# Half-height softened products, reordered attention openings and an early weight load in a two-layer decoder kernel

## What was changed

In the experts, the softmax parts are laid out in four copies instead of three (64 rows instead of 48), the weights `move` of gate stand in rows 0 to 63 and those of up in rows 64 to 127, and `softT` holds the same values in both halves. The softened products of an odd step open its sum instead of closing it and follow directly on those of the even step ahead. The mover's products have 128 columns (both halves at once) and two terms instead of three. In the first attention's opening, chunks are rotated, turned and loaded one by one. The feed-forward stage loads its weights in chunks of 1024 instead of 2048 columns, in five buffers instead of three, and then loads the causal attention's weights into the same buffer. The pair stage takes them from there, sums those of keys and values on ACT, clears its key buffers in eight pieces during the first two turns, and does the memory values' two steps earlier in a turn and the memory norm's statistics later.

```diff
-    R = 2 * 3 * GE
+    R = 2 * 4 * GE
+    M = 2 * R
@@ experts, ACT
-                act.activation(softT[j][0:R, h * 1024:(h + 1) * 1024],
-                               ps_m[h][0:R, :].bitcast(BF16), ACT.Copy).then_inc(softT_ready.sem, 1)
+                for n in range(2):
+                    act.activation(softT[j][rows(n), h * 1024:(h + 1) * 1024],
+                                   ps_m[h][0:R, :].bitcast(BF16), ACT.Copy).then_inc(softT_ready.sem, 1)
@@ experts, POOL
-            for j in range(2):
-                pool.memset(move[j][:, :, :], 0.0).then_inc(padded, 1)
-                pool.memset(softT[j][:, :], 0.0).then_inc(padded, 1)
@@ experts, PE: mover_rows
-                    terms = [(wh, wh), (wh, wlo), (wlo, wh)]
                     for k in range(KB):
-                        for n, (a, b) in enumerate(terms):
-                            mm = pe.matmul(ps_m[h][0:R, 0:w], part(a[j], "mover")[:, k, :], part(b[j], kind)[:, k, 0:w],
-                                           start=(k == 0 and n == 0), stop=(k == KB - 1 and n == 2))
+                        for n, term in enumerate((wh, wlo)):
+                            mm = pe.matmul(ps_m[h][0:M, 0:w], part(wh[j], "mover")[:, k, :], part(term[j], kind)[:, k, 0:w],
+                                           start=(k == 0 and n == 0), stop=(k == KB - 1 and n == 1))
@@ experts, PE: up_soft and up
+            def soft_first(n):
+                return n >= 2 and n % 2 == 1
...
+                first = soft_first(n)
+                if first:
+                    pe.wait_ge(raw_done.sem, raw_done.at(n - 2))
                 for h, ps in enumerate((ps_g, ps_u)):
-                    mm = pe.matmul(ps[n % 2][:, :], move[j][:, h, b * P:(b + 1) * P], softT[j][:, q * TW:(q + 1) * TW],
-                                   start=False, stop=True)
-                mm.then_inc(up_done.sem, 1)
+                    mm = pe.matmul(ps[n % 2][:, :], move[j][rows(h), b * P:(b + 1) * P], softT[j][rows(h), q * TW:(q + 1) * TW],
+                                   start=first, stop=not first)
+                if not first:
+                    mm.then_inc(up_done.sem, 1)
...
-                up_soft(c, q, b, j)
+                if not soft_first(n):
+                    up_soft(c, q, b, j)
+                if n >= 2 and n % 2 == 0:
+                    up_soft(*BLOCKS[n + 1], j)
@@ first attention, POOL (SP, ACT and DVE likewise)
-            for g in range(4):
-                if g:
-                    turned_low(0, 2 * g - 2)
-                    turned_low(0, 2 * g - 1)
-                if g == 1:
-                    angles(1)
-                front(0, g, 0)
+            for c in range(6):
+                front_chunk(0, c, 0)
+                turned_low(0, c)
+            angles(1)
@@ feed-forward
-    CW, BUFS = 2048, 3
+    CW, BUFS = 1024, 5
...
+            sp.wait_ge(signed, len(chunks))
+            at = 0
+            for src in next_weights:
+                sp.dma_start(fr.ahead[:, at:at + src.shape[1]], src).then_inc(fr.ahead_loaded, 16)
+                at += src.shape[1]
@@ pair stage, SP
-            for src, a, n, sem in zip((w_q, w_k, w_v, w_o), starts, sizes, w_loaded):
-                sp.dma_start(W[:, a:a + n], src).then_inc(sem, 16)
@@ pair stage, POOL
-            mcore.clear(pool)
...
+                    if isinstance(t, int) and t in (0, 1):
+                        mcore.clear(pool, t, g)
@@ pair stage, ACT
                         mcore.high_part(act, m, g)
+                    if g == 2 and live(m + 1):
+                        memory_values(m + 1, o)
                     if has_c and not mcore.alone(m):
                         mcore.exponentials(act, *following(m, g, p))
...
-                    if g == 2:
-                        if live(m + 1):
-                            memory_values(m + 1, o)
+            act.wait_ge(fr.ahead_loaded, 64)
+            for k in (1, 2):
+                a, b = starts[k], starts[k + 1]
+                act.activation(Wi[:, a:b], W[:, a:b], ACT.Abs, accum_out=wsum[:, k:k + 1]).then_inc(wsummed, 1)
             turn(-2, 0)
@@ pair stage, DVE
                     if g == 3:
-                        if live(m + 1):
-                            memory_values(m + 1, o)
+                        if live(m - 2):
+                            mln.statistics(dve, m - 2)
...
-                    if g == 2 and live(m - 2):
-                        mln.statistics(dve, m - 2)
+                    if g == 2 and live(m + 1):
+                        memory_values(m + 1, o)
...
-            for k, (a, size) in list(enumerate(zip(starts, sizes)))[0:3]:
-                dve.wait_ge(w_loaded[k], 16)
-                dve.tensor_reduce(wsum[:, k:k + 1], W[:, a:a + size], AX.X, ALU.add, apply_absolute_value=True).then_inc(wsummed, 1)
+            dve.wait_ge(fr.ahead_loaded, 64)
+            dve.tensor_reduce(wsum[:, 0:1], W[:, 0:sizes[0]], AX.X, ALU.add, apply_absolute_value=True).then_inc(wsummed, 1)
```

More of the change, by code:

```diff
@@ L269, in stage_ffn @@
         sd = fr.sb("f_sd", [P, HB, D], BF16, st)
-        wstage = [fr.sb(f"f_wstage{j}", [P, CW], F32, st) for j in range(BUFS)]
+        wstage = [fr.ahead[:, j * CW:(j + 1) * CW] for j in range(BUFS)]
         ln = LayerNorm(fr, st, "f")
@@ L503, in _ @@
                         high_part(q - 1, HB - 1)
-                    if q == 0 and b + 4 < len(chunks):
-                        sign(b + 4)
+                    if q == 0:
+                        for c in range(b + 4, b + 5) if b < 12 else range(2 * b - 8, 2 * b - 6):
+                            sign(c)
                     for at, step in ((2, integers), (5, copy_q), (5, copy_inverse)):
@@ L702, in wait_low, with rows @@
                 eng.wait_ge(xTl_pool.sem, xTl_pool.at(s - s // 4))
+        def rows(h):
+            return slice(h * R, (h + 1) * R)
         def number(c, q, b):
@@ L984, in soft_parts @@
                 wait(h)
-                for k in (0, 2):
+                for k in (0, 2, 3):
                     step(h, dve.tensor_copy(parts[:, :, k, :], exps))
@@ L1368, in context, with turn_chunk @@
                 sp.dma_start(cf[:, :], ctxT[s]).then_inc(ctx_loaded.sem, 16)
[L1370 to L1384, removed]
+            def turn_chunk(n, c, j):
+                r = c % 2
+                sp.wait_ge(t_low.sem, t_low.at(n, c + 1))
+                if c < QC:
+                    if late(n, 2):
+                        sp.wait_ge(scored.sem, scored.at(n - 2))
+                    out = kT[j][:, :, :, c, :].rearrange("p a h t -> p (a h) t")
+                else:
+                    if late(n, 1):
+                        sp.wait_ge(scored.sem, scored.at(n - 1, c - QC + 1))
+                    out = qT[:, c - QC, :, :, :].rearrange("p a h t -> p (a h) t")
+                sp.dma_start(out, rotp[r][:, :, :].rearrange("p a n -> p (a n)"), transpose=True).then_inc(t_done[r].sem, 16)
             def turn(s, p, start=None, last=False, last_x=False):
@@ L1391, in turn @@
                         wl.sync(sp, wlow, first_wo + 2 * g + 1, min(first_wo + 2 * g + 3, nchunks))
-                    if not last:
-                        turn_chunks(s + 1, g, 1 - p)
+                    if g and not last:
+                        turn_chunk(s + 1, 2 * g - 2, 1 - p)
+                        turn_chunk(s + 1, 2 * g - 1, 1 - p)
             sp.dma_start(posi[:, :, :].rearrange("p a s -> p (a s)"), positions).then_inc(loaded, 16)
@@ L1459, in front @@
             def front(n, g, j):
[L1460 to L1478, removed]
@@ L1612, in _ @@
             c_high_part(1, 1)
-            for g in range(4):
-                if g == 2:
[L1615 to L1619, removed]
-                    turned_high(0, 2 * g - 2)
-                    turned_high(0, 2 * g - 1)
-                chunk(0, 2 * g + 1, 0)
-                if g < 2:
-                    wl.scalar(act, 4 * g + 6, 4 * g + 8)
+            for c in range(8):
+                chunk(0, c, 0)
+                if c < 4:
+                    wl.scalar(act, 2 * c + 4, 2 * c + 5)
+                if 1 <= c < 7:
+                    turned_high(0, c - 1)
+                if c < 4:
+                    wl.scalar(act, 2 * c + 5, 2 * c + 6)
+            sine_part(1)
             turns(turn, act)
@@ L1741, in _ @@
             wl.vector(dve, wlow, 2, 4)
-            for g in range(4):
-                if g == 2:
-                    bound(1)
-                chunk(0, 2 * g, 0)
-                if g < 2:
-                    wl.vector(dve, wlow, 4 * g + 4, 4 * g + 6)
-                chunk(0, 2 * g + 1, 0)
-                if g < 2:
-                    wl.vector(dve, wlow, 4 * g + 6, 4 * g + 8)
+            for c in range(8):
+                chunk(0, c, 0)
+                if c < 4:
+                    wl.vector(dve, wlow, 2 * c + 4, 2 * c + 6)
+            bound(1)
             turns(turn, dve)
@@ L2738, in stage_pair @@
         oTl = fr.sb("c_oTl", [P, KB * P], BF16, st)
```

(21 more changed lines are left out.)

126 lines of the change are left out of this document (79 added, 47 removed).

## The program it belongs to

```python
x = _layernorm(x + _L0_attn_ref(x, ...))            # selective scan
x = _layernorm(x + _L0_xattn_ref(x, ctx_2048, ...)) # 16 heads, 4 key heads, keys from ctx and x
x = _layernorm(x + _L0_ffn_ref(x, W_g, W_u, W_d))   # sign(W) weights, int8 activations
x = _layernorm(x + _L1_attn_ref(x, Wq, Wk, Wv, Wo)) # ternary weights, causal
x = _layernorm(x + _L1_xattn_ref(x, ctx_2048, mask, ...))
x = _layernorm(x + _L1_ffn_ref(x, gate_w, mask_up_w, gate_proj_w, up_proj_w, down_proj_w, inv_map))

def _L1_ffn_ref(...):                               # N = 2048 tokens, 8 groups of 8 experts
    scores = softmax(x @ gate_w.T)
    topk_w, topk_idx = top_k(scores, 8)
    w_e = zeros((N, E)).at[arange(N)[:, None], topk_idx].add(topk_w)
    flat = w_e[:, inv_map]
    scalar = flat.sum(-1)
    soft = softmax(where(flat == 0, NEG_INF, flat), axis=-1)
    xg = x[:, None, :] + einsum('ngi,ghi->ngh', soft, mask_up_w)
    g = einsum('ngh,gih->ngi', xg, gate_proj_w)
    u = einsum('ngh,gih->ngi', xg, up_proj_w)
    d = einsum('ngi,ghi->ngh', silu(g) * u, down_proj_w)
    return einsum('ng,ngh->nh', scalar, d)
```

## Where the time went without the edit

| what | value |
|---|---|
| median of three runs | 2985.03 us |
| the profiled execution: own time, span | 2982.72 us, 2980.9 us |
| busy share of TensorE (PE), DVE, ACT, POOL | 90%, 64%, 53%, 44% |
| first attention's opening, 457 to 520 us: PE busy, granted clock | 28.67 us, 0.69 |
| feed-forward opening, 1250 to 1300 us | 27.62 us, 0.76 |
| pair stage's opening, 1502 to 1552 us | 29.24 us, 0.77 |
| pair stage's loop, 1600 to 2100 us | 448.89 us, 0.98 |
| experts' opening, 2150 to 2250 us | 85.31 us, 0.88 |
| experts, 2250 to 2950 us | 696.37 us, 1.00 |

### Its profile

How to read it: one execution, slowest core, us unless ns; L and a number is a source line. 1 busy time by engine, 2 the same in 40 slices (tenths; PEclk the granted TensorE clock), 3 DMA queues, 4 the chain that set the end, 5 groups by cost and what they waited for, 6 DMA issues and landing times. The chain is left out here.

```text
span 2980.9 us, 48653 instructions
## 1 busy us (share of the span) xinstructions
PE 2692.2 (90%) x16628; PEld 1555.8 (52%) x16892; DVE 1916.6 (64%) x3585; ACT 1574.0 (53%) x3629; POOL 1311.4 (44%) x1334
## 2 busy tenths in 40 slices
PE   6789895899999999769967988998889999999998
PEld 4667672455555555424435655665554444444443
DVE  5778895878777787578556887886463233332235
ACT  7999983655565665374427766676442221222121
POOL 3889885876776676134324111111042221222121
PEclk8999997999999999989978999999989999999999
DMA  4111114322121222140021000000021111111111
GB/s 162 40 55 48 43 33 131 71 50 36 39 42 39 42 39 39 17 167 1 1 85 47 19 16 15 15 16 23 8 94 62 65 32 65 62 62 33 65 32 67
DMA packets 151900, 147.56 MB, mean 50 GB/s; under 512 B 108417, under 2 KB 112897, under 8 KB 149538
## 3 DMA queue, kind: packets, MB, share of 16 engines
q1 hardware_dynamic: 151714, 145.17, 17.1%
HBM read 111.25 MB, written 4.52 MB: 39 GB/s over the span
## 5 line engine op out<-in xcount | busy, mean ns | idle before, releaser
L2071 POOL TENSOR_TENSOR s_state<-s_state,s_ct 128x512 f32<-128x512 f32 x256 | 326.9, 1307 | 81.3 <-DVE s_state L2246 79.3
L779 POOL TENSOR_TENSOR m_aTl<-m_prod,m_aTh 128x512 bf16<-128x512 f32 x88 | 101.7, 1155 | 583.7 <-ACT m_aTh L855 583.7
L2246 DVE TENSOR_TENSOR_SCAN s_state<-s_decay,s_psd 128x512 f32<-128x512 f32 x256 | 301.7, 1209 | 67.3 <-PE s_psd L2391 33.4
L1044 DVE TENSOR_TENSOR m_prod<-m_bank,m_gated 128x512 f32<-128x512 f32 x88 | 60.9, 692 | 437.1 <-ACT m_gated L853 437.1
L853 ACT ACTIVATE m_gated<-m_bank 128x512 f32<-128x512 f32 x88 | 52.5, 597 | 435.6 <-PE m_bank L1166 435.6
L1156 PE MATMUL m_bank<-m_xTl,m_wh 128*128 128x512 bf16 x704 | 268.5, 381 | 3.1 <-ACT m_wh L819 1.0
L1155 PE MATMUL m_bank<-m_xTh,m_wh 128*128 128x512 bf16 x671 | 256.0, 382 | 2.4 <-DVE m_prod L1044 2.4
L2391 PE MATMUL s_psd<-ident,s_v 128*128 128x128 f32 x1024 | 164.7, 286 | 43.3 <-DVE s_state L2246 21.9
L2147 ACT ACTIVATE s_decay<-s_dt,s_nega 128x508 f32<-128x508 f32 x256 | 181.5, 710 | 19.3 <-DVE s_state L2246 19.2
L2160 ACT ACTIVATE s_v<-s_uT,s_bT 128x512 f32<-128x512 f32 x256 | 182.1, 712 | 1.1 <-PE s_psd L2391 1.0
L2391 PEld LDWEIGHTS s_psd<-ident,s_v 128*128 128x128 f32 x1024 | 121.8, 146 | 89.9 <-ACT s_v L2160 47.9
(11 more groups left out here) (512 smaller groups left out, 8050.4 us busy)
## 6 DMA issues: line engine op xcount, KB each, us to landing
s_ct<-ssm_bc SPq DMA_DIRECT2D x64, 256.0 KB, 3.1
m_scale<-moe_scale SPq DMA_DIRECT2D x64, 256.0 KB, 3.1
m_stage<-in_moe_w_dram SPq DMA_DIRECT2D x16, 768.0 KB, 5.2
m_stage<-in_moe_w_dram SPq DMA_DIRECT2D x8, 864.0 KB, 8.1
X<-in_x_dram SPq DMA_DIRECT2D x4, 1024.0 KB, 11.0
a_cf<-in_ctxT_dram SPq DMA_DIRECT2D x16, 256.0 KB, 2.8
a_wstage<-in_xa_wq_dram SPq DMA_DIRECT2D x8, 512.0 KB, 3.9
a_wstage<-in_xa_wo_dram SPq DMA_DIRECT2D x8, 512.0 KB, 3.9
```

Source lines behind the costliest of these rows:

```text
L2071: pool.tensor_tensor(h, h, ct[t % 4][:, s * P:(s + 1) * P].unsqueeze(1).broadcast_to([P, KB, P]), ALU.mult).then_inc(weighted, 1)
L2246: dve.tensor_tensor_scan(state[i % RING][:, :], decay[t % 2][:, s, :, :].rearrange("p m t -> p (m t)"), ps_d[i % 2][:, :], 0.0, ALU.mult, ...
```

## On the chip

New time over old: 0.987, so faster.

The new kernel takes 2945.28 us, the median of three runs (2945.09 to 2945.43), beside 2985.03 us before: a ratio of 0.987 with a 95% interval of 0.9856 to 0.9884. Run again later, beside runs of the kernel before at a median of 2978.77 us, it took 2945.6 us (0.989, 0.9873 to 0.9906), so the gain is 33 to 40 us, where 42 were forecast. The profiled execution of after took 2945.43 us with a span of 2943.6 us.

What follows compares the result with a forecast made beforehand. Four stages had different limits, with TensorE bounding the experts (busy 696.4 of 700 us). Gains of 18.6 + 9 + 7 + 4 + 5 + 2 = 45.6 us, shaded to 42, gave 2943 us, range 2922 to 2967.

Steps and rivals of the forecast that it cites:

- The softened products: Expert stage: half-height products on separate halves run side by side, four costing two slots; 43 x 0.43 = 18.6 us.
- its weakest term: Expert stage: the 18.6 us from half-height products overlapping, which no row of the profile before showed.
- The mover rows: Expert stage: eight of 24 products fewer in each of eight sections; 9.5 us, of which 9 counted.
- The memory values: Attention pair: moved steps attack TensorE's 11.3 us wait for DVE's low half; 7 us counted.
- The feared price: Attention pair: ScalarE's exponentials held back 1.6 us in each of 16 turns; without overlap too, near 2991 us; slower 0.03.
- The pair's opening: Attention pair's opening: loses a 2.46 us DVE clip, two sums on DVE and a short DMA wait; 4 us.
- The first attention's opening: First attention: TensorE waits 14.7 us for a_rot, and finer interleaving should recover 5 us.
- The feed-forward opening: Feed-forward stage: held by DMA and a normalization chain; smaller chunks give 2 us.
- the shading: Whole kernel: the summed gain of 45.6 us lowered to 42, giving 2943 us.

## Review

### Why the forecast of 2943 us was right, and most of its terms were not

The new kernel took 2945.28 us where 2943 had been forecast, because errors cancelled: the hit is luck. The gain has two main causes. The attention pair gave 22.7 us, twice the 11 forecast: 13 to 14 us of them come from a stall of DVE at two jumps of its loop, which no term had held, and 9 from an earlier place of two steps. The expert stage gave 14.4 us, half of the 27.6 forecast.

**The softened products: the mechanism was right, the size was half.** The forecast took four half-height products for two slots and counted 43 x 0.43 = 18.6 us. They do run side by side: two start at the same instant, and the next two 0.22 us later. But four cost 0.63 us and not 0.43: the weight load of the first of them, and that of the full-height product behind them, start only 0.01 us ahead of their product, where a load between full products starts a whole slot (0.216 us) ahead, and each switch of height costs 0.10 us. The saving is 0.864 - 0.63 = 0.23 us for each four, 43 x 0.23 = 9.8 us. With the same products left in twos the kernel took 2953.15 us, 7.9 us more: a pair then costs 0.42 us, as much as two full slots. The Trainium skill, "TensorEngine Tiling (Array Packing)", section "Key Properties", says that changing the tiling mode drains TensorE and that different tiles can load weights and multiply in parallel. The trace agrees with the second by the equal starts, and its 0.10 us at each switch fits the first; no run separates a drain from the late weight load. The prediction had called this its weakest term, since no row of the kernel before showed such products.

**The mover rows: right, less a new wait.** A third fewer products were to give 9 us. A section of three blocks fell from 4.01 to 2.61 us, one of two blocks from 2.96 or 2.73 to 1.76, which is 9.2 us in the loop's seven sections. But the fourth copy of the mover columns, which the new layout needs, is made last on POOL. TensorE waited 2.7 us for it at one place in the loop, and right behind that wait the granted clock was at half for 3.4 us, which made the mover products there 1.7 us longer. 9.8 + 9.2 - 2.7 - 1.7 = 14.6 us stands beside the 14.8 us by which the loop shrank (739.1 to 724.3). With the copy made earlier, wait and half clock were both gone, the loop was another 4.4 us shorter, and the kernel took 2940.55 us. With the old expert stage in the new kernel the time was 2961.36 us, 15.8 more, which bounds the whole stage's share by a timed run.

**The memory values: right, and a little more than counted.** The wait of TensorE of 11.3 us in all for DVE's low half was counted as 7 us. It vanished, and the loop's turns fell from 34.2 to 32.6 us. Moving these steps alone in the old kernel gave 9.6 us, and taking the move back in the new one cost 9.0. The feared price, exponentials held back by 1.6 us in each turn, would have made turns longer and did not show.

**The stall that was overlooked: 13 to 14 us.** In the old kernel DVE stood 5.4 and 5.1 us at the loop's two jumps back, waiting for nothing that the profile names, while an instruction queue moved four packets; the two turns concerned lost 7.4 and 6.9 us. The loss is larger than the stall: TensorE stood for it too, up to 4.6 us, and the granted clock then went to half for 6.8 us. In the new kernel the stall is gone, although nobody had aimed at it: two sums went from DVE to ACT, so that the loop of 258 instructions stands two places earlier in DVE's stream. Adding two one-column clears to DVE, ahead of the loop, brought back the stall, the packets and 12.9 us (2958.19 us). The row stood in the waits of the old kernel, where TensorE's 8.9 us for it (two waits of up to 4.6) come right behind the 11.3 us that the prediction did read, and the turns of 41 us beside 34 were there to be read. The Trainium skill, "Runtime: NRT & Kernel Launch", section "Instruction fetch mechanics", says that a taken branch whose target lies outside the two blocks at hand forces a fetch before execution goes on. The trace agrees in kind: DVE's 5.4 us fall together with the instruction packets, and in the new kernel neither is there at the jumps. Which places of a loop are good these runs do not say; with eight clears on DVE ahead of the loop the stall stayed away too.

**The pair's opening: gained and given back.** The forecast was 4 us from a short clip, two sums moved and a DMA wait. The first turn indeed fell from 14.4 to 10.8 us. The turns behind it grew from 20.4 and 21.1 us to 23.0 and 22.7, and by the ninth both kernels stood at 1704.3 us. The granted clock in those turns was 0.72 and 0.80 after, against 0.79 and 0.84 before, and DVE waited 9.1 us for TensorE's scores there instead of 6.3. In a run that changed only the stage ahead (two sign passes per step), the clock was 0.83 in both, the turns took 20.6 and 20.5 us, and the pair stage 607.6 us instead of 613.9. Of that difference 2.7 us also occur between kernels with the same code up to that point (611.2 to 613.9). POOL's clearing of the key buffers, a rival, is not it: with the clearing on DVE, DVE's passes of 128x4 in these turns took 1.38 us on average instead of 1.06, the turns did not get shorter, and the kernel took 2946.38 us. That the clock is the cause is argued and not shown; a run that changes TensorE's activity alone is missing.

**The first attention's opening: half.** Counted as 5 us, the stage gave 2.5. The wait for the rotated chunks fell from 14.7 to 11.2 us only (a second wait for them, of 2.7 us, went away), and waits of 7.3 and 6.5 us for POOL remain beside it. No run took this part apart.

**The feed-forward opening: the wrong sign.** Smaller chunks were to give 2 us, and the stage grew by 3.7. Halved buffers, freed one per step by a sign pass on ACT, hold the load to 185 GB/s (266 before, from 1280 to 1300 us), so that the last sign pass starts at 1328.1 us instead of 1309.7. With two passes per step the load ran at 298 GB/s, the stage lost 5.2 us and the kernel took 2934.92 us. The prediction had counted on the smaller chunks alone, and had not asked who frees their buffers and how often.

In sum: experts 13 us short of the forecast, the first attention 2.5 short, the feed-forward stage 6 worse, the pair 12 better, the scan 1.4 better without a change (in the other trace of the new kernel it took 464.1 us, as before, so this is chance). 45.6 - 13.2 - 2.5 - 5.7 + 11.7 + 1.4 = 37.3 us, against 42 that the shading left. With two sign passes per step and the mover's copy made first, the kernel took 2929.5 us, 16 us below the new one.

### What to carry to other kernels

Half-height products pay only in groups: price the switch between heights (0.10 us each way here) beside the slots saved, and put as many of them in a row as the accumulators allow. When a wait of TensorE is priced, read the granted clock behind it: here 2.7 us of waiting cost 4.4, because 3.4 us at half clock followed. In a loop, compare the turn that holds the jump back with the others: a long one with the engine idle on "issue" and instruction packets in the DMA view is a cost of the code's place, which two instructions can bring or take away, and which can be mistaken for the merit of any other edit. When buffers are made smaller, read who frees them and how often per step, since that sets the load's rate.

### What the runs showed of the hardware

Two products on separate halves of the array start at the same instant, and still a lone pair costs 0.42 us beside 0.43 for two at full height, with weight loads that start only 0.01 us ahead at a change of height. DVE's loop of 258 instructions stands 5.1 to 5.4 us at each jump back, or not at all, depending on two instructions ahead of it. The granted clock fell from 2.4 to 1.2 GHz when TensorE stood up to 4.6 us at those jumps, and again behind its wait of 2.7 us for POOL in the experts; with the stall or the wait gone it stayed at 2.4 there. And a stage whose code was unchanged ran 607.6 us instead of 611.2 to 613.9 after the stage ahead of it had changed, with the granted clock at 0.83 in two of its turns where it had been 0.72 and 0.80.
